# A scheduled attention-and-FFN decoder: every step of the plan laid in a new order

### What is the reference?

```python
# x, ctx: (16, 256, 512) f32; 16 heads everywhere
# layer L0: RMS norm, cross attention on ctx, head size 64, no bias, no mask
x = x + softmax(q(rms(x) * norm_w) @ k(ctx).T) @ v(ctx) @ wo
# layer SA: self attention, head size 32, biases, mask (256 x 256)
x = layernorm(x + mha(x, x, tgt_mask)) * ln1_g + ln1_b
# layer CA: cross attention on ctx, head size 32, biases, mask (256)
x = layernorm(x + mha(x, ctx, src_mask)) * ln2_g + ln2_b
# FFN: 512 -> 2048 -> 512, relu
x = layernorm(x + relu(x @ w1.T + b1) @ w2.T + b2) * ln3_g + ln3_b
```

### What was edited?

A new order of the same tokens.

No instruction is added or taken away. The places of nearly all tokens change against each other: exps, transposes and attends of the heads by a place or two, projections and item ends by up to some heads, weight pieces by more (`wo0` ahead of `k2`, `k6` ahead of `q6`). The first six loads keep their order. Of the 54 weight pieces, 22 change the engine of their low-part subtraction: 12 go from VectorE to GpSimd (q0, q1, wo1, k3, wo2, q4, wo3, q5, k7, w2.5, w1.4, w1.6), 10 from GpSimd to VectorE (v1, v3, v5, wo4, wo5, w2.0, w2.2, w2.6, w2.7, w1.7), a net two fewer on VectorE. The diff is cut to the lines of the start, of heads 47 to 80 and of the end; the old lines stand first, then the new.

```diff
--- before.py
+++ after.py
-*cT0 *k0 f0 f1 *q0 *xT0 k0a k0b *v0 rms0 rms1 f2 q0a sumsq0 q0b v0a *xT1 v0b f3
-s0 *cT1 *k1
-s1 sumsq1 q1a e0 q1b k1a e1 t0 k1b
-s3 *q1 +v1 t1 v1a e2 e3 v1b a0 t2 a1
-s4 m0.0 +k2
-s5 e4 inv0 *v2 k2a e5 t3 k2b q2a q2b *wo1 a2 t4 a3 m0.1 nv0
-s6
-s7 rep0 +wo0 k3a k3b v2a out0 e6 e7 rep1 v2b a4 wo0.0 t5
-s8
-s9 *q2 inv1 t6 q3a e8 e9 +q3 q3b a5 t7
-s10 m1.0 e10 a6 v3a
-s11 a7 t8 v3b m1.1 e11 t9 inv2 nv1 +v3 a8 t10 k4a k4b out1
-s12 wo0.1 a9
-s13 m2.0 e12 q4a a10 q4b e13 rep2 t11 wo1.0 t12
...
-s47 a43 mask.sa1 e46 +q6 inv9 +k6 wo8.1 e47 v10a a44 t45 t46
-s48 m9.0 v10b t47 *v6 e48
-s49 a45 k11a k11b a46 m9.1 a47 e49 nv9 rep9
-s50 t48 out9 q11a
-s51 e50 q11b a48 wo9.0
-s52 e51 t49 t50 e52 wo9.1 +q7
-s53 a49 v11a ln0.stats e53
-s54 t51
-s55 ln0.center a50 e54 t52 e55 v11b a51 t53
-s56
-s57 m10.0 k12a t54 ln0.rsqrt a52 e56 ln0.scale k12b a53 res.sa1 inv10
-s58 e57 a54 t55 t56 ca0.0
-s59 rep10 e58 ca0.1 m10.1 a55
-s60 a56 t57 nv10 e59 t58 q12a
-s61 e60 q12b out10
-s62 e61 rep11 +v7 v12a t59 a57 v12b
-s63 *k7 a58 e62 e63 mask.ca0 wo10.0 a59 t60 +wo6 e64
-s64 wo10.1 t61
...
-s66 q13b a61 k13a
-s67 m11.0 res.ca0 e66 t63 k13b t64 a62 m11.1 nv11 a63 e67 t65 v13a
-s68 out11 v13b e68
-s69 a64 t66 wo11.0 wo11.1 +cT2.1 ln1.stats t67
-s70 e69 a65 a66 ln1.center t68 k14a
-s71 e70 t69 e71 ln1.rsqrt a67
-s72 ln1.scale k14b a68 a69 t70 rep12
-s73 e72 ca1.0 t71 ca1.1
-s74 inv12 m12.0 t72 a70 res.ca1 e73 v14a +w1.0 e74 a71
-s75 m12.1 v14b
-s76 a72 nv12 e75 t73 t74 q14a
-s77 out12 e76 q14b
-s78 e77 t75 a73 a74
-s79 t76 rep13 wo12.0 +w2.0 a75 wo12.1 mask.ca1 e78 e79
-s80 t77 q15a +wo7 inv13 e80
...
-s94 t92 wo14.0
-s95 +w2.2 e94 m15.0 h1a *w1.3 e95 t93 h1b +w1.5 t94 *w2.3 a92 h2a h2b t95 +w2.6 inv15 wo14.1 a93 *w2.5 m15.1 a94
-y0
-y1 h3a rep15 a95 *w1.4 h3b nv15
-y2 out15
-y3 *w1.6 wo15.0 +w2.7 wo15.1 h4a h4b h5a *w2.4 ln3.stats h5b ln3.center h6a
-y4 +w1.7
-y5 ln3.rsqrt h6b h7a ln3.scale h7b
-y7 h8a h8b h9a ln4.stats h9b h10a
-y8 h10b h11a h11b
-y9 ln4.center h12a h12b
-y10
-y11 h13a h13b
-y12 h14a h14b h15a h15b
-y13
-y14 ln4.rsqrt ln4.scale ln5.stats res.ffn1 ln5.center ln5.rsqrt ln5.scale
-y15
+k0a *cT0 f0 f1 *k0 +q0 *xT0 f2 rms0 rms1 *v0 k0b q0a sumsq0 q0b f3 v0a *xT1 v0b
+s0 *cT1
+s1 q1a sumsq1 *k1 e0 e1 q1b k1a t0
+s3 +q1 t1 k1b e2 e3 a0 v1a v1b +wo0
+s4 a1 t2 +k2 rep0 m0.0 inv0
+s5 e4 t3 k2a *v1 k2b a2 e5 q2a q2b +wo1
+s6 a3 m0.1 e6 nv0 t4 k3a *v2 k3b e7 a4
+s7 v2a out0 v2b t5 q3a
+s8 *q2 t6 inv1
+s9 q3b e8 e9 t7 a5 wo0.0 rep1 t8 a6
+s10 a7 v3a m1.0 +q3
+s11 e10 v3b t9 m1.1 nv1 a8 *v3 t10 k4a e11 k4b a9 m2.0 wo0.1 out1
+s12 inv2
+s13 q4a t11 q4b e12 e13 a10 a11 wo1.0 q5a rep2 m2.1 +k3
...
+s47 +k6 mask.sa1 m9.0 t45 e46 e47 v10a v10b
+s48 +q6 wo8.1 a44 inv9 a45 t46 t47 e48 rep9 k11a
+s49 *v6 k11b a46 a47 m9.1 e49 nv9
+s50 t48 q11a out9 e50
+s51 t49 q11b a48
+s52 e51 t50 wo9.0 e52
+s53 wo9.1
+s54 a49 e53 +k7 ln0.stats a50 t51
+s55 v11a ln0.center e54 t52 ln0.rsqrt +q7 e55
+s56 v11b res.sa1 a51 t53
+s57 a52 t54 ln0.scale k12a e56 m10.0 k12b a53
+s58 e57 a54 inv10 rep10 t55 t56 e58
+s59 ca0.0 ca0.1 a55 m10.1 t57
+s60 t58 e59 e60 a56 nv10 q12a
+s61 q12b e61 out10 +v7 a57 a58
+s62 v12a t59
+s63 e62 mask.ca0 v12b wo10.0 t60 a59
+s64 inv11 e63 t61 wo10.1 m11.0 e64 a60 +wo6
...
+s66 t63 q13b a61 e66 k13a
+s67 k13b t64 a62 m11.1 e67 a63 nv11 rep11
+s68 res.ca0 t65 v13a out11 e68
+s69 v13b a64 t66 wo11.0
+s70 wo11.1 +cT2.1 e69 a65 ln1.stats t67 t68 ln1.center a66 e70 k14a
+s71
+s72 t69 a67 ln1.rsqrt ln1.scale e71 k14b e72 a68 t70
+s73 a69 ca1.0 t71 rep12 ca1.1
+s74 a70 m12.0 e73 inv12 t72 v14a
+s75 a71 +w1.0 res.ca1 m12.1 e74 v14b a72 e75
+s76 nv12 rep13 t73 t74
+s77 q14a e76 out12 q14b t75 a73
+s78 e77 a74 t76 wo12.0 e78
+s79 mask.ca1 a75 t77 wo12.1
+s80 e79 m13.0 q15a *w2.0
...
+s94 a89 +w1.5 e93 a90 t92 e94 wo14.0 a91 m15.0 h1a t93 *w2.2 h1b wo14.1
+s95 t94 a92 inv15 a93 e95 h2a *w2.6 h2b *w1.3 a94 t95 rep15 m15.1
+y0 *w2.7
+y1 *w2.3 a95 nv15 h3a h3b
+y2
+y3 out15 wo15.0 wo15.1 +w1.4 ln3.stats *w2.4 h4a +w1.6 h4b h5a ln3.center +w2.5 h5b
+y4
+y5 *w1.7 h6a h6b h7a ln3.rsqrt ln3.scale h7b
+y7 h8a h8b h9a h9b h10a
+y8 h10b h11a
+y9 h11b res.ffn1 h12a h12b
+y10 h13a h13b
+y11 ln4.stats h14a
+y12 ln4.center h14b ln4.rsqrt ln4.scale h15a h15b
+y13 ln5.stats ln5.center
+y14 ln5.rsqrt
+y15 ln5.scale
```

More of the change, by code:

```diff
@@ L100 @@
-s14 q5a *k3 q5b wo1.1 a11 a12 rep3
-s15 m2.1 t13 nv2 v4a e14 e15 v4b out2
-s16
-s17 t14 t15 a13 m3.0 e16 inv3 k5a k5b *wo2 a14 wo2.0 e17 wo2.1
-s18 a15 m3.1
-s19 t16 k6a e18 rep4 e19 k6b t17 +k4 nv3
-s20
[L107 to L113, removed]
+k0a *cT0 f0 f1 *k0 +q0 *xT0 f2 rms0 rms1 *v0 k0b q0a sumsq0 q0b f3 v0a *xT1 v0b
@@ new lines @@
+s0 *cT1
+s1 q1a sumsq1 *k1 e0 e1 q1b k1a t0
+s2
+s3 +q1 t1 k1b e2 e3 a0 v1a v1b +wo0
[9 more added lines that the diff above has]
+s13 q4a t11 q4b e12 e13 a10 a11 wo1.0 q5a rep2 m2.1 +k3
+s14 t12 q5b a12 e14 e15
+s15 v4a inv3 v4b t13 wo1.1 nv2 t14 e16
+s16
+s17 out2 a13 a14 +wo2 rep3 k5a k5b t15 t16 m3.0 wo2.0 e17 wo2.1
@@ L114 @@
+s18
+s19 a15 e18 m3.1 e19 nv3 k6a t17 k6b
+s20
+s21 inv4 a16 t18 e20 t19 a17 rep4 e21 m4.0 q6a q6b +k4 out3
+s22 +q4
+s23 v5a v5b e22 a18 a19 t20 rep5 wo3.0 e23 t21 wo3.1 m4.1
+s24 *cT2.0 nv4 a20 t22 +wo3 v6a v6b
+s25 q7a out4 e24 inv5 +q5 q7b e25 k7a k7b a21 m5.0 a22 t23 e26 wo4.0
+s26
+s27 wo4.1 zero0.0 m5.1 a23 nv5 t24 +v4 out5 e27 t25 v7a v7b wo5.0 rep6 e28
 s28
-s29 e28 wo5.1 t26 e29 a25 sa0.0 sa0.1 t27 m6.0 inv6 t28 rep7
+s29 a24 wo5.1 t26 e29 inv6 a25 sa0.0 sa0.1 a26
 s30
-s31 a26 q8a q8b k8a e30 k8b m6.1 a27 a28 nv6 t29 out6 +v5 v8a t30 v8b mask.sa0 wo6.0 e31 inv7
@@ L136 @@
-s50 t48 out9 q11a
-s51 e50 q11b a48 wo9.0
-s52 e51 t49 t50 e52 wo9.1 +q7
-s53 a49 v11a ln0.stats e53
-s54 t51
-s55 ln0.center a50 e54 t52 e55 v11b a51 t53
-s56
-s57 m10.0 k12a t54 ln0.rsqrt a52 e56 ln0.scale k12b a53 res.sa1 inv10
-s58 e57 a54 t55 t56 ca0.0
-s59 rep10 e58 ca0.1 m10.1 a55
-s60 a56 t57 nv10 e59 t58 q12a
-s61 e60 q12b out10
-s62 e61 rep11 +v7 v12a t59 a57 v12b
-s63 *k7 a58 e62 e63 mask.ca0 wo10.0 a59 t60 +wo6 e64
-s64 wo10.1 t61
-s65 inv11 q13a t62 a60 e65
-s66 q13b a61 k13a
-s67 m11.0 res.ca0 e66 t63 k13b t64 a62 m11.1 nv11 a63 e67 t65 v13a
@@ L154 @@
-s68 out11 v13b e68
-s69 a64 t66 wo11.0 wo11.1 +cT2.1 ln1.stats t67
-s70 e69 a65 a66 ln1.center t68 k14a
-s71 e70 t69 e71 ln1.rsqrt a67
-s72 ln1.scale k14b a68 a69 t70 rep12
-s73 e72 ca1.0 t71 ca1.1
-s74 inv12 m12.0 t72 a70 res.ca1 e73 v14a +w1.0 e74 a71
-s75 m12.1 v14b
-s76 a72 nv12 e75 t73 t74 q14a
-s77 out12 e76 q14b
-s78 e77 t75 a73 a74
-s79 t76 rep13 wo12.0 +w2.0 a75 wo12.1 mask.ca1 e78 e79
-s80 t77 q15a +wo7 inv13 e80
-s81 a76 m13.0 a77 t78 t79 e81
-s82 q15b a78 a79
-s83 m13.1 e82 nv13 t80 k15a e83
@@ L184 @@
-y2 out15
-y3 *w1.6 wo15.0 +w2.7 wo15.1 h4a h4b h5a *w2.4 ln3.stats h5b ln3.center h6a
-y4 +w1.7
-y5 ln3.rsqrt h6b h7a ln3.scale h7b
-y6 ffn1.0 ffn1.1
-y7 h8a h8b h9a ln4.stats h9b h10a
-y8 h10b h11a h11b
-y9 ln4.center h12a h12b
-y10
-y11 h13a h13b
-y12 h14a h14b h15a h15b
-y13
-y14 ln4.rsqrt ln4.scale ln5.stats res.ffn1 ln5.center ln5.rsqrt ln5.scale
-y15
+s31 t27 k8a t28 *v5 m6.0 e30 k8b q8a mask.sa0 q8b m6.1 a27 a28 nv6 e31 t29 inv7 out6 t30 v8a v8b zero0.1 wo6.0
+s32 +k5 t31 a29 wo6.1
+s33 q9a e32 m7.0 *wo4
@@ new lines @@
+s34 e33 q9b rep7 t32 e34
+s35 m7.1 a30 e35 a31 zero1.0 nv7 k9a t33 out7
+s36 k9b e36
+s37 a32 t34 wo7.0 e37 e38 a33
+s38 wo7.1
+s39 t35 *wo5 t36 inv8 e39 a34 v9a v9b a35
+s40 t37 zero1.1 sa1.0 res.sa0 e40
+s41 a36 sa1.1 t38 a37
+s42 e41 t39 q10a m8.0 e42
+s43 q10b t40 a38 e43
+s44 a39 t41 m8.1 e44 nv8 k10a out8
+s45 t42 k10b a40 t43 a41 wo8.0 rep8
+s46 e45 t44 a42 a43
+s47 +k6 mask.sa1 m9.0 t45 e46 e47 v10a v10b
+s48 +q6 wo8.1 a44 inv9 a45 t46 t47 e48 rep9 k11a
+s49 *v6 k11b a46 a47 m9.1 e49 nv9
@@ new lines @@
+s50 t48 q11a out9 e50
[13 more added lines that the diff above has]
+s64 inv11 e63 t61 wo10.1 m11.0 e64 a60 +wo6
+s65 q13a e65 t62
+s66 t63 q13b a61 e66 k13a
@@ new lines @@
+s67 k13b t64 a62 m11.1 e67 a63 nv11 rep11
[12 more added lines that the diff above has]
+s80 e79 m13.0 q15a *w2.0
+s81 a76 e80 +wo7 a77 inv13 t78 t79
@@ new lines @@
+s82 e81 q15b a78 e82
+s83 m13.1 a79 nv13 t80 e83
+s84 out13 k15a t81 k15b t82 a80 e84 wo13.0
+s85
+s86 wo13.1 a81 ln2.stats e85 t83
+s87 ln2.center a82 ln2.rsqrt e86 +w1.1 rep14 t84 e87 res.ffn0
+s88 a83 v15a m14.0 +w1.2 t85 +w2.1 ln2.scale t86 a84 inv14
+s89 e88 a85 t87 v15b e89 a86
+s90 t88 ffn0.0 e90
+s91 ffn0.1 a87 t89 e91 a88
+s92 m14.1 nv14 t90 e92 out14 h0a
+s93 h0b t91
+s94 a89 +w1.5 e93 a90 t92 e94 wo14.0 a91 m15.0 h1a t93 *w2.2 h1b wo14.1
+s95 t94 a92 inv15 a93 e95 h2a *w2.6 h2b *w1.3 a94 t95 rep15 m15.1
```

### What does the profiler show before the change?

How to read it: one execution, slowest core, us unless ns; L and a number is a source line. 1 busy time by engine, 2 the same in 40 slices (tenths; PEclk the granted TensorE clock), 3 DMA queues, 4 the chain that set the end, 5 groups by cost and what they waited for, 6 DMA issues and landing times.

```text
span 432.6 us, 9127 instructions; the slowest of 8 cores (430.4 to 432.6 us)
## 1 busy us (share of the span) xinstructions
PE 420.7 (97%) x3190; PEld 394.9 (91%) x3190; DVE 331.3 (77%) x776; ACT 303.0 (70%) x778; POOL 124.2 (29%) x165
## 2 busy tenths in 40 slices
PE   8999999999999999999999999999999999999994
PEld 8899999999998999999999999889889889899893
DVE  2798877787978888888999799989998665545036
ACT  3689686579675688798878886989799754232240
POOL 0236222003010435044071075314472422505000
PEclk9999999999999999999999999999999999999999
DMA  7935321340411076516560639046570641000001
GB/s 205 317 113 170 123 98 50 111 152 8 148 48 51 11 185 190 130 48 155 179 170 0 148 100 253 3 118 176 120 215 34 196 145 50 0 2 2 0 34 64
DMA packets 18173, 46.75 MB, mean 108 GB/s; under 512 B 2768, under 2 KB 3792, under 8 KB 18128
## 3 DMA queue, kind: packets, MB, share of 16 engines
q1 hardware_dynamic: 18128, 46.17, 36.9%
HBM read 32.53 MB, written 1.05 MB: 78 GB/s over the span
## 4 chain that ended last, share of the span: by engine, by line
PE 80%; DVE 10%; DMA 4%; issue 2%; SPq 2%; ACT 2%; DVEq 0%; ACTq 0%
PE job L286 47%; PE out L838 8%; PE probsT L821 7%; PE scores L286 5%; PE probsT L286 5%; PE scores L789 3%; PE scores L811 2%; DMA rows_sb<-in_acts 2%; PE job L664 2%; DVE scores L1220 2%; DVE pT_lo L1233 2%; DMA pack<-nat 2%; SPq L647 1%; DVE nat L1165 1%; ACT probs L974 1%
## 5 line engine op out<-in xcount | busy, mean ns | idle before, releaser
L286 PE MATMUL job<-region,ring 128*128 128x256 f32 x960 | 125.8, 285 | 1.1 <-DVE region L1044 0.9
L286 PEld LDWEIGHTS job<-region,ring 128*128 128x128 f32 x960 | 118.6, 191 | 2.4 <-DVE region L1044 1.1
L1054 POOL TENSOR_TENSOR ring<-stage,ring 128x1024 fp32r<-128x1024 f32 x25 | 60.2, 2419 | 69.5 <-ACT ring L910 69.4
L1233 DVE TENSOR_TENSOR pT_lo<-probsT,pT_hi 128x512 fp32r<-128x512 f32 x96 | 64.8, 682 | 8.4 <-ACT pT_hi L982 7.6
L982 ACT ACTIVATE pT_hi<-probsT 128x512 fp32r<-128x512 f32 x96 | 56.7, 600 | 16.3 <-PE probsT L821 8.3
L974 ACT ACTIVATE probs<-scores,neg_max 128x256 f32<-128x256 f32 x128 | 59.4, 475 | 6.3 <-DVE neg_max L1220 4.4
L821 PE MATMUL probsT<-ident,probs 128*128 128x128 f32 x384 | 56.3, 273 | 0.0
L1092 POOL COPY inv_rep<-inv_sum 128x512 f32<-128x512 f32 x16 | 12.8, 797 | 137.9 <-DVE inv_sum L1229 117.9
L1220 DVE CUSTOM_DVE_ANT_0 scores<-scores,mask_add 128x256 f32<-128x256 f32 x128 | 51.4, 441 | 0.1
L286 PE MATMUL job<-ring,region 128*128 128x256 f32 x384 | 51.2, 285 | 0.0
L286 PEld LDWEIGHTS job<-ring,region 128*128 128x128 f32 x384 | 47.7, 191 | 0.6 <-DVE nat L1165 0.2
(11 more groups left out here) (148 smaller groups left out, 738.8 us busy)
## 6 DMA issues: line engine op xcount, KB each, us to landing
stage<-in_w SPq DMA_DIRECT2D x47, 512.0 KB, 3.9
pack<-nat SPq DMA_DIRECT2D x96, 128.0 KB, 2.4
rows_sb<-in_rows SPq DMA_DIRECT2D x3, 768.0 KB, 7.0
stage<-in_acts SPq DMA_DIRECT2D x4, 512.0 KB, 4.8
rows_sb<-in_acts SPq DMA_DIRECT2D x2, 512.0 KB, 11.6
x<-in_x SPq DMA_DIRECT2D x2, 512.0 KB, 12.2
out<-x SPq DMA_DIRECT2D x3, 256.0 KB, 2.0
rows_sb<-in_w SPq DMA_DIRECT2D x1, 512.0 KB, 10.5
```

Source lines behind the costliest of these rows:

```text
L286: mm = pe.matmul(out, lhs[a], rhs[b], start=first and n == 0, stop=last and n == 2)
L1054: ins = eng.tensor_tensor(lo[:, rest], raw[:, rest], hi[:, rest], ALU.subtract)
L1233: dve.tensor_tensor(pT[1][:, g % 2, :, :], two(probsT_ps[g % 2]), pT[0][:, g % 2, :, :], ALU.subtract).then_inc(s_pT_lo, 1)
```

### What were the times without the change?

| | before |
|---|---|
| time, median of 3 | 434.01 us |
| span of the profiled execution | 432.6 us (slowest of 8 cores, 430.4 to 432.6) |
| TensorE (PE) busy | 420.7 us, 97% |
| PE weight loads (PEld) | 394.9 us, 91% |
| VectorE (DVE) busy | 331.3 us, 77% |
| ScalarE (ACT) busy | 303.0 us, 70% |
| GpSimd (POOL) busy | 124.2 us, 29% |
| granted TensorE clock, mean | 0.998 |
| HBM traffic | 78 GB/s over the span |

### Did it help?

New time over old: 1.0328, so slower.

The new order takes 448.49 us (median of 4 runs, 447.80 to 450.96) against 434.02, by now a median of 4 as well: slower by 14.5 us, a ratio of 1.0328 with a 95% interval of 1.0297 to 1.0360. The profiled execution spans 449.2 us on its slowest core; the eight cores span 444.0 to 449.2 (before 430.4 to 432.6). The core of 449.2 us shows two stretches of 3.4 us at half clock (1.2 GHz), in which its TensorE lost some 4 us; the cores without such a stretch span 444.0 to 445.4. So some 13 of the 14.5 us are the order's own, and the rest is the clock of single cores.

A forecast was written before the change was run, and what follows sets the result against it. TensorE was taken to bound the kernel nearly everywhere, leaving about 12 us idle. With 0 at either end and about 1.8 us off in the middle, 434.0 - 1.8 = 432.2 us, range 428.0 to 437.6.

The forecast's parts named there:

- TensorE bounds the kernel, so only its 12 us of idle time can change: Whole kernel: TensorE busy 420.7 of 432.6 us with the same matmuls, so only about 12 us idle, plus small stalls, can change.
- the middle of the kernel: Five 20 us slices between 220 and 340 us: 3.6 us of TensorE idle time, about half (1.8 us) to go.
- The strongest rival: VectorE or GpSimd results just behind their matmuls: 0.6 us waits in six more places, 437.6 us; slower by over 0.3%: 0.26.
- The change of engines: 22 low-part subtractions change engines, 12 to GpSimd and 10 to VectorE: 2.5 us less VectorE work.
- The start and the end: First 20 us (about 2.4 us idle) and closing normalisation after the last matmul (6.3 us idle): 0 change at either.

### Why was the prediction wrong?

**"TensorE bounds the kernel, so only its 12 us of idle time can change": right as a description, wrong as a bound.** The time was indeed lost as TensorE's idle time, and the matmuls and the 5.95 us behind the last one stayed as they were. But idle time of 12 us bounds only what can be gained. What can be lost has no such bound: it went to 23.7 us.

**The step that failed: the middle of the kernel, forecast to give up half of its 3.6 us of idle time, 1.8 us off.** Instead TensorE lost 12.5 us more on cores that kept the full clock, and the kernel went from 434.02 to 448.49 us (ratio 1.0328, 1.0297 to 1.0360). I read that VectorE was 96 to 99% busy in three slices of 20 us and took the net two subtractions fewer on it as relief. Its busy time rose instead, from 331.3 to 340.7 us. I costed a subtraction moved to GpSimd by its own 2.4 us there, off the path, and not by what it does to the VectorE instruction that runs beside it.

**The main cause: GpSimd's subtractions of 2.4 us now run beside short VectorE steps that read only SBUF, and hold them up until they end.** A product of 128x2 for the row maxima, 0.16 us when alone, lasted 1.6 to 2.4 us at five heads, ending within 0.02 us of GpSimd's instruction; the normalisations' scaling of 128x512 in two instructions went from 1.41 to 3.54 us. Over the kernel the time by which VectorE's instructions outlast their usual length rose from 9.5 to 21.3 us. These steps stand on the chain of a head: scores, maxima, exp, transposes, products; behind four of the five products TensorE lost 1.2 to 1.7 us each, behind the fifth nothing. The proof is the run that kept order and engines and only cut GpSimd's subtractions into eight short instructions: 1.0153 of the time before instead of 1.0328, on cores at full clock 438.8 us instead of 445.0 (before: 431.5), a product of 2.14 us back at 0.20, and TensorE's loss over the first 50 heads back from 16.4 to 10.9 us (before: 10.5). The same cut in the old order gained nothing (1.0017, 1.0000 to 1.0033; on cores at full clock it cost 2.5 us), so it is not a gain of its own. By stretch, the cut takes back 5.5 us up to head 50 and 1.6 between heads 60 and 90; another 1.0 us at `y4`, where a centring step beside w2.5 is stretched by 2.2 us, is read from the trace only, since there the cut kernel has a late piece of its own. That is about 8 of 12.5 us, of which 7 are shown by experiment and 1 is argued. The net gain is smaller, 6.2 us on cores at full clock, mainly since the late piece at `y4` costs the cut kernel 1.8 us.

**The strongest rival, "results set just behind the matmul that needs them, 0.6 us at six more heads, 437.6 us": right in its shape, too small by a factor of three or more.** There are more places than six, and TensorE lost up to 1.7 us at one. I took the length of a wait from the longest of before (0.6), where the collisions happened to fall off the path: in the old list eight VectorE instructions were stretched too, by 0.2 to 2.3 us, but TensorE had work in hand at nearly all of them. The trace of the kernel before had the sign: a mean of 270 ns for a product of 128x2 whose median is 160.

**The change of engines, forecast as 2.5 us of relief for VectorE: wrong in a way that the runs turned around.** Putting all 22 pieces back on their old engines made the new order slower still, 1.0495 (1.0452 to 1.0537) of the time before. The engines chosen with the new list fit it; it is the list's order that lost the time. Moving seven colliding pieces to VectorE gave 1.0238 (1.0191 to 1.0284), and on cores at full clock 443.1 us instead of 445.0: with 8.6 us more to do, VectorE served TensorE no worse.

**The start and the end, forecast at 0: right for the end, near for the start.** The end is the same 5.95 us. In the first 20 us TensorE is idle for 1.5 to 3.6 us on the eight cores, against 1.5 to 2.7 before (medians 2.4 and 2.1), so what the new order adds there is some 0.3 us, less than cores differ.

**What stays open.** Between heads 50 and 60, around the first normalisation of SA, 4.9 us are lost instead of 2.4, and short GpSimd instructions changed little (4.4). Of what they leave, 0.9 us is a wait of the order's own: two groups of transposes, `ca0.0` and `ca0.1`, stand next to each other, and the second waits for VectorE's part of k12. With the weight pieces k7 and q7 set later in the list the stretch lost 5.1 us, but 2.1 of these are a cost of that move, which put 2.02 us of ScalarE's work in front of an exp. So the two pieces seem to explain most of the difference there; no run shows it free of that cost. The remaining 2 us or so, spread elsewhere, these runs don't separate. Some 1.5 us of the 14.5 are half-clock stretches on single cores.

### What carries over to other kernels?

A unit that runs in the shadow is not free when it shares something with the unit on the path: before moving work to GpSimd, or moving it in time, list which VectorE instructions read only SBUF and will run beside it, and look for rows whose mean or longest time is far above the median. Long GpSimd instructions are the danger, not GpSimd work as such: here the same 30 subtractions in eight parts each took the stretched time from 21.3 to 2.9 us and gave back about half of the loss, at some 1 us or more of GpSimd time per piece; a piece that then comes late takes part of the gain away, and so does a piece moved in the list, which takes its work on the other engines along. And in a kernel whose bottleneck is 97% busy, the reserve for a gain is the idle 3%, while a loss has no such bound: the forecast for a re-laid schedule of equal work needs a wide range on the slow side.

### What did the runs show of the hardware?

- A VectorE instruction of 128x2 with both operands in SBUF lasted up to 2.36 us (usual 0.16) and ended within 0.02 us of the GpSimd subtraction beside it; with that subtraction in parts of 128x128 the longest was 0.53 us. Instructions with an operand in PSUM were not stretched: of the 96 at L1233 (median 0.68 us), 11 started beside a GpSimd subtraction and took 0.69 us at most.
- GpSimd pays as well: subtractions of 2.39 us lasted 2.83 us where VectorE was already at work, and eight parts of 128x128, estimated at 0.42 us each from the sizes of 1.27 and 2.39 us, took 0.45 us each when nothing was beside them, 4.3 us together beside VectorE (219 us) and 5.46 us at 366 us.
- TensorE's clock fell to half (1.2 GHz) for stretches of 3.4 us on single cores, three of them on two cores in the profiled run of the new order and, ahead of the last matmul, none on any core in that of before. The two on the slowest core cost its TensorE some 4 us together; the one on the other core cost some 0.8 us, and its span, 445.0 us, is like its neighbours'.
